# Padding the rows of the DRAM copy of split Q and K, from which the first layer loads its stacks

### What is the reference?

```python
q = (x @ wq).reshape(b, s, H, hd)          # x normalised; H = 16, hd = 8
k = (x @ wk).reshape(b, s, H, hd)
scores = jnp.einsum('bqhd,bkhd->bhqk', q, k) / np.sqrt(hd)
scores = jnp.where(causal, scores, jnp.finfo(scores.dtype).min)
attn = jax.nn.softmax(scores, axis=-1)
o = jnp.einsum('bhqk,bkhd->bqhd', attn, v).reshape(b, s, d)
h = x + rmsnorm(o @ wo, attn_norm_w)
ffn = jax.nn.silu(h @ w1) * (h @ w3) @ w2
...
x = x + s * g                              # g = silu(dense + experts)
```

### What was edited?

Each row of 512 bfloat16 values in the DRAM buffer is followed by 16 values that nothing writes or reads. Two neighbouring rows are then no longer contiguous, and the load's pattern names j (eight head pairs) and t (512 tokens) as dimensions of their own: what was 8 KB in one piece for a partition is eight pieces of 1 KB. The bytes, the transfers, their order and their waits stay as they are.

```diff
-        qk_dram = nc.dram_tensor("qk_first", [B, 2, PARTS, P, T], BF16, kind="Internal").ap()
+        qk_dram = nc.dram_tensor("qk_first", [B, 2, PARTS, P, T + 16], BF16, kind="Internal").ap()[:, :, :, :, 0:T]
...
                             src = qk_dram[r, t, part:part + (n if step else 1), half * D * J:(half + 1) * D * J, :]
-                            src = src.rearrange("s (d j) t -> s d (j t)", d=D)
+                            src = src.rearrange("s (d j) t -> s d j t", d=D)
                             if not step and n > 1:
-                                src = src.to_broadcast([n, D, J * T])
+                                src = src.to_broadcast([n, D, J, T])
                             p0 = 64 * half + c0 * D
-                            sp.dma_start(stack[p0:p0 + n * D].rearrange("p j t -> p (j t)"), src)\
+                            sp.dma_start(stack[p0:p0 + n * D], src)\
                                 .then_inc(stacks_loaded[r % 2], 16)
```

### What does the profiler show before the change?

The page is one execution under the profiler, slowest core; times in us unless marked ns, Lnnn a source line. Parts: engine busy times, 40 slices in busy tenths (PEclk is TensorE's granted clock), DMA queues, the critical chain, the costliest instruction groups (busy, mean ns, idle before and its releaser), DMA issues. The chain is left out here.

```text
span 2793.2 us, 40628 instructions
## 1 busy us (share of the span) xinstructions
PE 1731.5 (62%) x14232; PEld 1093.1 (39%) x14232; DVE 1427.6 (51%) x2776; ACT 1117.2 (40%) x2408; POOL 1017.3 (36%) x1174
## 2 busy tenths in 40 slices
PE   2751046667867777856756754755166848989663
PEld 2520023344545544533433432422143526666431
DVE  4580044554654654654754753743477525555453
ACT  4331024334444444444344442442233535555353
POOL 2117742112122122143243242252313764444576
PEclk7565568778989888977767767777578989999886
DMA  7202101133233234132132131121401225555333
GB/s 223 68 21 79 52 33 48 30 104 110 81 115 115 82 111 123 58 99 77 53 96 76 51 96 60 48 62 50 109 21 35 78 66 170 170 168 175 106 105 93
DMA packets 208724, 245.67 MB, mean 88 GB/s; under 512 B 23324, under 2 KB 173388, under 8 KB 205356
## 3 DMA queue, kind: packets, MB, share of 16 engines
q1 hardware_dynamic: 132160, 132.87, 15.6%
q0 software_dynamic: 34080, 89.70, 10.6%
q10 hardware_dynamic: 42284, 20.49, 2.6%
HBM read 154.70 MB, written 88.28 MB: 87 GB/s over the span
## 5 line engine op out<-in xcount | busy, mean ns | idle before, releaser
L772 ACT ACTIVATE probs_first<-back_first 128x512 f32<-128x512 f32 x640 | 347.7, 597 | 512.8 <-PE back_first L615 508.8
L1026 DVE TENSOR_REDUCE row_max_first<-front_first 128x1 f32<-128x512 f32 (+3 forms) x704 | 410.5, 634 | 272.3 <-PE front_first L564 266.2
L559 PE MATMUL front_first<-k_first,q_first 48*128 48x128 bf16 (+3 forms) x1024 | 161.5, 362 | 302.6 <-DMA k_first<-qk_first 145.9
L1890 DVE TENSOR_REDUCE row_max_second<-front_second 128x1 f32<-128x512 f32 (+3 forms) x352 | 204.6, 634 | 76.2 <-PE front_second L1575 75.4
L1716 ACT ACTIVATE probs_second<-back_second 128x512 f32<-128x512 f32 x320 | 173.3, 593 | 131.1 <-PE back_second L1620 131.1
L587 PE MATMUL back_first<-q_first,k_first 51*128 51x512 bf16 (+3 forms) x1024 | 148.6, 351 | 101.6 <-ACT probs_first L772 96.1
L559 PEld LDWEIGHTS front_first<-k_first,q_first 48*128 48x128 bf16 x1024 | 48.8, 102 | 384.6 <-DMA k_first<-qk_first 153.0
L929 POOL TENSOR_SCALAR root_row_first<-ssum_first 128x4 f32<-128x4 f32 x48 | 9.5, 198 | 519.7 <-ACT sq_first L816 519.5
L953 POOL DMA_INDIRECT late_first<-expert_out,slot_id_first x128 | 124.6, 973 | 151.7 <-DVE late_first L1226 111.9
L641 PE MATMUL out_first<-probs_first,v_first 128*32 128x512 f32 (+3 forms) x2048 | 176.1, 490 | 0.1
L1791 POOL DMA_INDIRECT expert_in<-normed_second,slot_id_second x128 | 123.3, 963 | 117.2 <-DVE expert_id_second L1981 75.7
(11 more groups left out here) (305 smaller groups left out, 3973.7 us busy)
## 6 DMA issues: line engine op xcount, KB each, us to landing
normed_second<-in_moe_w POOLq DMA_DIRECT2D x144, 192.0 KB, 3.0
normed_first<-in_moe_w SPq DMA_DIRECT2D x136, 192.0 KB, 3.2
qk_first<-parts_first SPq DMA_DIRECT2D x32, 384.0 KB, 7.0
expert_in<-zeros_first ACTq DMA_DIRECT2D x16, 640.0 KB, 3.9
normed_second<-expert_in POOLq DMA_DIRECT2D x36, 256.0 KB, 3.7
expert_out<-late_second POOLq DMA_DIRECT2D x36, 256.0 KB, 2.8
expert_in<-zeros_first ACTq DMA_DIRECT2D x8, 1088.0 KB, 6.5
normed_first<-expert_in SPq DMA_DIRECT2D x34, 256.0 KB, 2.9
```

The costliest lines, as they stand in the source:

```text
L559: pe.matmul(dst[half][:, c, 0:(i + 1) * P], q[rows, j0 + c, i * P:(i + 1) * P], k[rows, j0 + c, 0:(i + 1) * P], start=(c == 0), stop=False)
L772: act.activation(probs[:, (5 * g + u) % UNITS, half, :], back[use].tile[:], ACT.Exp).then_inc(back[use].taken, 1)
L1026: dve.tensor_reduce(row_max[:, i, h0:h0 + heads], src[:, :, 0:(i + 1) * P], AX.X, ALU.max)\
L1890: dve.tensor_reduce(row_max[:, i, h0:h0 + heads], src[:, :, 0:(i + 1) * P], AX.X, ALU.max)\
```

### How long did it take before?

| | |
|---|---|
| Time, median of 3 runs | 2801.26 us (2800.88 to 2803.41) |
| The profiled execution | 2794.89 us, span 2793.2 us |
| TensorE busy | 1731.5 us (62%) |
| VectorE busy | 1427.6 us (51%) |
| ScalarE busy | 1117.2 us (40%) |
| GpSimd busy | 1017.3 us (36%) |
| DMA | 245.67 MB in 208724 packets, mean 88 GB/s |

### What did the forecast say?

First-layer TensorE waits for stacks, loaded mainly by two or three DMA engines, were taken to bound the kernel. Over 15 batch rows, 1 to 2.4 us more per load adds 15 to 36 us, nearly all on the path: 2822 us, range 2760 to 2890.

### What happened to the run time?

The edit cost 3.3% of the run time.

| | before | after |
|---|---|---|
| Time, median of 4 runs | 2801.07 us | 2892.27 us |
| Ratio, with its 95% interval | | 1.0332 (1.0314 to 1.0351) |
| Span of the profiled execution | 2793.2 us | 2890.4 us |
| DMA packets | 208724 | 230229 |
| Bytes moved | 245.67 MB | 245.67 MB |

A forecast was written before the change was run, and what follows sets the result against it.

The forecast's parts named there:

- the wait lies on the path: First layer: TensorE's waits for late stacks, 145.9 us in all, hold up the kernel; VectorE and ScalarE idle too.
- a load hangs on two or three engines: Stack loads: the engines with the largest transfers set the 28.4 us; the first carries 0.557 MB in 68 pieces of 8 KB.
- The pace that I took for one engine: Stack loads: 152 GB/s at a DMA share of 0.48 gives 19.8 GB/s for one busy engine, 0.562 MB in 28.4 us.
- The cost of a piece: First engine, stack loads: 476 more pieces at 2 to 5 ns, 1 to 2.4 us a load, 15 to 36 us in all.
- other queues get in between: Stack loads: shorter pieces let other queues in between, a gain for those queues, given no size.
- Poor alignment of starts every 1,056 B: Stack loads: pieces that start every 1,056 B are less well aligned, a cost given no size.
- The strongest way to the other side: Stack loads: four-dimensional pattern cut over eight or more engines, loads under 12 us, three quarters of 146 us waits gone, 2690 us.

### Why was the prediction right in its direction and too low in its size?

**The main cause, shown.** The change cuts the stack loads of Q and K from pieces of 8 KB into pieces of 1 KB while most of each load still runs on the same two or three of 16 DMA engines. The longer load is waited out by TensorE, and through it by the other engines: the wait for the last stack grew from 145.9 to 232.2 us, 86.3 of the 91 us by which the time rose. That it takes both, short pieces and few engines, is what two runs show in which each of the six copies came by a transfer of its own and so over eight engines: 2739.22 us with pieces of 1 KB and 2735.57 us with pieces of 8 KB, where the kernels with joined copies took 2892.27 us and 2801.07 us. The short pieces lengthened the loads even there (the second row's from 16.9 to 23.7 us), but the kernel hardly felt it: TensorE's waits for the stacks were 26.5 us longer and its waits for ScalarE 22.2 us shorter.

**That the wait lies on the path: right.** It grew by 86.3 us and VectorE's wait for TensorE's scores by 86.6 us. In one batch row the load grew by 6.1 us (28.4 to 34.5 us) and the wait by 6.1 us (7.12 to 13.23 us).

**That a load hangs on two or three engines, by the transfers' outer count of 3, 2 or 8: right, before and after.** In stretches of the second row's load, with no other queue at work, the DMA share was 0.13 with either kernel, which is 2.1 of 16 engines; with one transfer for each copy of eight partitions it was 0.52, 8.3 of 16, and the kernel was 67 us faster. This is the rule of the Trainium skill, "DMA: Bandwidth & Descriptors", "Why a DMA increments its semaphore by 16 and not by 1": a transfer is spread over the largest number of engines up to 16 that divides the slowest dimension of both sides. The trace agrees with it. The pace that I took for one engine, 19.8 GB/s, came from a stretch with much other traffic and was too low (26 GB/s with pieces of 8 KB and nothing else); so the near match of what one engine would move in a load (0.562 MB) with what the first one carries (0.557 MB) owed something to luck, as part of the 28.4 us is start and other traffic.

**The cost of a piece: the step that failed.** The forecast took 2 to 5 ns for each of 476 more pieces on the first engine, which has a part in every transfer and so takes 544 pieces instead of 68. It had this from the mean packet times of two other queues, and made it 1 to 2.4 us for a load and 15 to 36 us in all. Measured, the first load grew by 7.0 us (26.0 to 33.0 us), 15 ns a piece, and the second, which shares the DMA engines with no other queue, by 6.3 us (25.2 to 31.4 us), 13 ns a piece. This put the time at 2892 us instead of 2822 us, just above the range that ended at 2890 us.

About half of that cost lies in the packets themselves. The median packet takes 27, 46, 84 and 159 ns for 512 B, 1 KB, 2 KB and 4 KB, and 314 ns for 8 KB: some 38 ns for each KB and 8 ns besides. So eight packets of 1 KB take 54 ns more than one of 8 KB, between 7 and 8 ns for each more, or 3.7 us for 476. Where nothing disturbs them there is no gap between them: the two stretches of the second row's load have the same share, 0.13, at 52 and at 45 GB/s. The forecast found only 2 to 3 ns in the means of two queues, 27 ns for 485 B and 139 ns for 2,632 B. By the medians above, a packet of 2,632 B takes some 106 ns: the packets of that queue were slower than their size alone makes them, which hid the fixed part.

The other half is not spread evenly over the pieces. For one thing, a busy engine takes packets of two queues in turn. Packets, MB and share of the load's queue (q1) and of one that clears a buffer in 512 B packets (q10), in the first row's load, before (66 to 70 us) and after (62 to 65 us):

```profile
q1 hardware_dynamic: 26, 0.20, 11.6%
q10 hardware_dynamic: 26, 0.01, 1.1%
```

```profile
q1 hardware_dynamic: 93, 0.09, 8.7%
q10 hardware_dynamic: 92, 0.05, 5.2%
```

Each queue gets as many packets as the other. With short pieces the clear thus slips in eight times as often for the same bytes of the load, which moved 0.09 MB in 3 us instead of 0.20 MB in 4 us. The forecast had named that other queues get in between, as an unpriced gain of theirs, but not as a loss of the load. For another, the short pieces are slow in some stretches even with no other queue at work, as in this one of the second row's load after:

```profile
151.00:152.00 1.00, 0.00 (x0) 0.00 (x0) 1.00 (x1) 0.08 (x1) 0.00 (x0) 0.53 0.13 17
```

At the same share of 0.13 only 17 GB/s are moved instead of 45: many packets take three to five times as long. The 8 KB pieces have slow stretches too, so not all of this is the price of short pieces. Where it comes from, and how much each of the two costs in all rows, stays open.

The Trainium skill, "DMA: Bandwidth & Descriptors", "Why small descriptors are slow (HBM only)", gives a fixed cost of about 3 cycles for each packet; at the 850 MHz that the same page of the Trainium skill has for the fabric ("Where 436 GB/s comes from") that is an estimate of 3.5 ns. The packets here show 7 to 8 ns, and the whole load grew by 13 to 15 ns a piece.

**Poor alignment of starts every 1,056 B: left unpriced, and without effect.** With 256 values of padding instead of 16 the kernel took 2894.83 us.

**A wait that the forecast did not see.** The first row's stack loads are issued in 25.8 us instead of 7.7 us, and SyncE, which issues the expert weights too, is held up: one wait for these grew from 29.8 to 34.8 us. With the stacks' 86.3 us that makes 91.3 us of the profiled span's 97.2 us; the last 6 us were not traced.

**The strongest way to the other side**, that the new pattern is spread over eight or more engines, did not happen. Forced by separate transfers, such a spread gave 2736 to 2739 us, not the 2690 us that the forecast put on it: with pieces of 8 KB the wait for stacks fell by 98.4 us, but that for ScalarE's probabilities rose by 27.1 us.

### What carries over to other kernels?

Before the length of the pieces is weighed, count the engines that a transfer runs on: the DMA share of a stretch with no other traffic, times 16. A load that hangs on two or three engines pays for each further piece on the first of them (8 to 15 ns here), and if its end is waited for, it pays once for every load. To price a piece, compare packets of two sizes in a stretch without other traffic, and then the growth of a whole load: the first gave half of the second here. A queue's mean packet time gives neither. And when a wait is shortened, look for the one behind it: the time falls only until the next engine holds up the same work.

### What did the runs show of the hardware that was not expected?

A DMA packet took 8 ns and 38 ns for each KB, over sizes from 512 B to 8 KB, with no gap between packets of 1 KB in quiet stretches. A busy engine served two queues packet by packet, so a queue's part of the engine went by the length of its packets: a load in pieces of 8 KB gave little away to a queue of 512 B packets, and one in pieces of 1 KB more than a third of the busy time (5.2% against 8.7%).

Eight engines are not three or four times as good as two or three. With a transfer for each copy of eight partitions, 24 pieces of 8 KB are left for each engine instead of 68 on the first, but the second load fell only from 25.2 to 16.9 us and the first from 26.0 to 23.4 us: the median packet of 8 KB took 627 ns instead of 314 ns, and eight busy engines moved 92 GB/s in a stretch where two move 52. Something that these loads share, the source, the eight partitions of the destination or other, limits them; it was not tried which.

The time that SyncE needs to issue a load goes by more than the number of transfers. For the first row's bytes, twelve transfers were issued in 7.7 us with pieces of 8 KB and in 25.8 us with pieces of 1 KB over few engines; 24 transfers over eight engines were issued in 8.1 us with pieces of 8 KB and in 17.1 us with pieces of 1 KB. Both the number of pieces and how few engines take them count. That the second part is the backlog of these engines fits the numbers, but was not tried by itself.
